# A graph kernel's hop stage: the last period as a list of its own, and the last pair as two single graphs

**Profile.** How to read it: one execution, slowest core, us unless ns; L and a number is a source line. 1 busy time by engine, 2 the same in 40 slices (tenths; PEclk the granted TensorE clock), 3 DMA queues, 4 the chain that set the end, 5 groups by cost and what they waited for, 6 DMA issues and landing times.

```text
span 1237.2 us, 36973 instructions
## 1 busy us (share of the span) xinstructions
PE 1194.1 (97%) x13418; PEld 1033.2 (84%) x13418; DVE 1004.1 (81%) x3874; ACT 811.9 (66%) x2787; POOL 631.4 (51%) x551
## 2 busy tenths in 40 slices
PE   9899999999998999999999999799999999999985
PEld 8677878778786999999999999688888888888874
DVE  7788888888884776776776775579999999999996
ACT  3688988898986222222222322688888888888883
POOL 5767877778753121121121120366667666666763
PEclk9899999999998999999999999899999999999999
DMA  5101011010000100000000000000010010001001
GB/s 187 40 28 52 28 43 37 28 52 28 28 2 1 43 1 0 0 0 0 0 0 0 0 0 9 9 11 28 28 37 28 28 41 33 28 28 37 20 19 44
DMA packets 15179, 31.78 MB, mean 26 GB/s; under 512 B 1584, under 2 KB 4400, under 8 KB 15024
## 3 DMA queue, kind: packets, MB, share of 16 engines
q1 hardware_dynamic: 12336, 25.96, 6.2%
q10 hardware_dynamic: 2688, 3.81, 0.9%
HBM read 21.38 MB, written 8.39 MB: 24 GB/s over the span
## 4 chain that ended last, share of the span: by engine, by line
PE 84%; DVE 8%; DMA 4%; issue 2%; ACT 1%; POOL 1%; DVEq 0%; POOLq 0%; SPq 0%; ACTq 0%
PE bank L1062 15%; PE bank L182 14%; PE bank L221 12%; PE bank L1359 10%; PE bank L230 6%; PE bank L243 5%; PE bank L1369 5%; PE bank L1350 4%; PE bank L518 4%; DMA xin<-x_in 4%; PE bank L479 3%; PE bank L492 3%; PE bank L214 2%; DVE stats L757 1%; PE bank L174 1%
## 5 line engine op out<-in xcount | busy, mean ns | idle before, releaser
L1092 ACT ACTIVATE hid<-bank,b_folded 128x512 f32<-128x512 f32 x128 | 88.1, 689 | 252.8 <-PE bank L182 252.8
L684 ACT ACTIVATE probs<-probs,least 128x128 f32<-128x128 f32 x512 | 198.5, 395 | 45.0 <-DVE least L786 43.0
L1271 POOL TENSOR_TENSOR h_probs<-h_probs,shares 128x512 f32<-128x512 f32 x128 | 133.1, 1040 | 178.4 <-DVE shares L1613 176.9
L1488 ACT ACTIVATE h_probs<-h_probs,h_least 128x128 f32<-128x128 f32 x512 | 198.6, 398 | 5.1 <-DVE h_least L1601 5.1
L393 POOL TENSOR_TENSOR probs<-probs,a_shares 128x512 f32<-128x512 f32 x128 | 132.2, 1042 | 50.5 <-DVE a_shares L813 50.4
L1062 PE MATMUL bank<-w_hi,hid_hi 128*128 128x256 f32 x512 | 146.5, 286 | 1.8 <-DVE hid_lo L1114 1.8
L1062 PE MATMUL bank<-w_hi,hid_lo 128*128 128x256 f32 x512 | 145.6, 284 | 0.0
L1062 PE MATMUL bank<-w_lo,hid_hi 128*128 128x256 f32 x512 | 145.4, 284 | 0.0
L1112 DVE CAST hid_hi<-hid 128x512 fp32r<-128x512 f32 x128 | 85.0, 664 | 73.7 <-ACT hid L1092 73.7
L1359 PE MATMUL bank<-h_probsT,z 128*32 128x128 f32 x4096 | 129.8, 276 | 4.7 <-DVE z L1627 3.6
L156 POOL TENSOR_SCALAR var_eps<-moments 128x4 f32<-128x4 f32 x16 | 3.6, 228 | 242.0 <-DVE moments L151 241.9
(11 more groups left out here) (141 smaller groups left out, 3545.9 us busy)
## 6 DMA issues: line engine op xcount, KB each, us to landing
xin<-x_in SPq DMA_DIRECT2D x16, 512.0 KB, 3.6
out<-y SPq DMA_DIRECT2D x32, 256.0 KB, 2.0
adj_sb<-adj_in SPq DMA_DIRECT2D x16, 256.0 KB, 3.8
h_adj_sb<-adj_in SPq DMA_DIRECT2D x16, 256.0 KB, 3.0
acts<-w ACTq DMA_DIRECT2D x2, 1024.0 KB, 11.3
rows<-vec_rows ACTq DMA_DIRECT2D x1, 640.0 KB, 6.7
acts<-wq ACTq DMA_DIRECT2D x1, 256.0 KB, 4.8
acts<-wk ACTq DMA_DIRECT2D x1, 256.0 KB, 5.0
```

What stands on the lines that cost most here:

```text
L684: last = nc.scalar.activation(probs[pair][:, j, h, :], probs[pair][:, j, h, :], ACT.Exp, scale=-1.0, bias=least[pair][:, j, h:h + 1], accu ...
L1092: nc.scalar.activation(hid[m % RING][:, :], bank[m % RING][:, :], ACT.Gelu, bias=b1_folded[:, m:m + 1]).then_inc(gelu_done, 1)
L1271: nc.gpsimd.tensor_tensor(part, part, shares[slot % 2][:, :, :].unsqueeze(3) .broadcast_to([128, PAIR, KH, N]), ALU.mult).then_inc(normali ...
L1488: last = nc.scalar.activation(probs[pair][:, j, h, :], probs[pair][:, j, h, :], ACT.Exp, scale=-1.0, bias=least[pair][:, j * H + h:j * H + ...
```

**Timings so far.**

| | us |
|---|---|
| time, median of 3 runs | 1240.72 (1240.54 to 1240.75) |
| the profiled execution's own time | 1239.1 |
| its span | 1237.2 |
| TensorE busy | 1194.1 (97%) |
| VectorE busy | 1004.1 (81%) |
| ScalarE busy | 811.9 (66%) |
| GpSimd busy | 631.4 (51%) |

**Reference program.**

```
q, k, v = x @ Wq.T + bq, x @ Wk.T + bk, x @ Wv.T + bv        # split into 8 heads
p  = softmax(where(adj == 0, -16384, q @ k.T))               # per head, 128 x 128
z  = v
repeat 4 times:  z = 0.9 * (p @ z) + 0.1 * v
y  = x + z
out = (y - mean(y)) / sqrt(var(y) + 1e-5) * gamma + beta     # over 256 features
```

**Modification.** The loop over periods ends one period earlier. What it leaves (the rest of groups 13 and 14 and all of group 15) stands in a list of its own on each engine, in another order. In it the second pair of group 15 is no longer one chain: each of its two graphs has its own chain of hops, its own PSUM bank (the pair's old bank, and one that the projections used), and its own norm and store. Group 15's pair 0 stays a pair.

```diff
-                PERIODS = range(-2, GROUPS + 2)
+                one_bank = (chain_bank[1], lin[0])
+                PERIODS = range(-2, GROUPS - 1)
+                last = GROUPS - 1
...
 # SyncE, after the stores of groups 0 to 14
+                    store(GROUPS - 1, 0)
+                    for j in (0, 1):
+                        sp.wait_ge(one_ready[j], 1)
+                        sp.dma_start(out[GROUPS - 1, :, PAIR + j, :], y[(GROUPS - 1) % 2][1][:, j, :])\
+                            .then_inc(one_stored, 16)
...
 # GpSimd
+                    z_parts(last - 1)
+                    residual(last - 1)
+                    normalise_round(last - 1, 5)
...
+                    normalise_round(last, 4)
+                    z_parts(last)
+                    normalise_round(last, 5)
+                    normalise_round(last, 6)
+                    normalise_round(last, 7)
+                    residual(last)
+                    root((last - 1) * 2 + 0)
+                    root((last - 1) * 2 + 1)
+                    root_one(0)
+                    root(last * 2 + 0)
+                    root_one(1)
...
 # TensorE
+                    def forward_one(hop, j):
+                        if hop == 0:
+                            pe.wait_ge(pt_copied, last * SLOTS + 6 + 2 * j)
+                            pe.wait_ge(z0_ready, last * 2 + 2)
+                            pe.wait_ge(z_ready[1], last * HOPS)
+                        else:
+                            pe.wait_ge(one_z[j], hop)
+                        z_ = z[1][:, j, :] if hop else z0[last % 2][:, PAIR + j, :]
+                        for half in range(KH):
+                            for c in range(4):
+                                h = 4 * half + c
+                                product = nc.tensor.matmul(
+                                    one_bank[j][D * c:D * (c + 1), half * N:(half + 1) * N],
+                                    z_[:, h * D:(h + 1) * D], probsT[1][:, 2 * j + half, c * N:(c + 1) * N],
+                                    start=True, stop=True, tile_position=(0, D * c))
+                        product.then_inc(one_fwd[j], 1)
...
+                    back(last - 1, 0, 1)
+                    forward(last - 2, 1, 3)
+                    transpose_probs(last - 1, 5)
+                    transpose_probs(last - 1, 6)
+                    transpose_probs(last - 1, 7)
+                    back(last - 2, 1, 3)
+                    forward(last - 1, 0, 2)
+                    scores(last, 1)
+                    forward(last - 1, 1, 0)
...
+                    forward(last - 1, 1, 3)
+                    forward(last, 0, 0)
+                    transpose_probs(last, 4)
+                    back(last - 1, 1, 3)
+                    transpose_probs(last, 5)
+                    back(last, 0, 0)
+                    transpose_probs(last, 6)
+                    transpose_probs(last, 7)
+                    forward_one(0, 0)
+                    forward(last, 0, 1)
+                    forward_one(0, 1)
+                    back_one(0, 0)
+                    back(last, 0, 1)
+                    back_one(0, 1)
+                    forward_one(1, 0)
...
+                    back_one(3, 0)
+                    forward_one(3, 1)
+                    back_one(3, 1)
...
 # ScalarE
+                    copy_hop(last - 1, 0, 1)
+                    exponentials(last, 1)
+                    copy_probs(last - 1, 4)
+                    copy_hop(last - 2, 1, 3)
+                    copy_probs(last - 1, 5)
+                    copy_probs(last - 1, 6)
+                    copy_probs(last - 1, 7)
+                    exponentials(last, 2)
...
 # VectorE
+                    keep_round(last, 4)
+                    mask_round(last, 4)
+                    take_hop(last - 1, 0, 2)
+                    invert_sums(last, 2)
+                    keep_round(last, 5)
+                    take_hop(last - 1, 1, 0)
+                    keep_round(last, 6)
+                    invert_sums(last, 3)
+                    mask_round(last, 5)
+                    invert_sums(last, 4)
+                    keep_round(last, 7)
+                    mask_round(last, 6)
+                    values(last, 1)
+                    take_hop(last - 1, 1, 1)
+                    final_centre(last - 2, 1)
+                    mask_round(last, 7)
...
+                    take_one(0, 0)
+                    take_hop(last, 0, 1)
+                    take_one(0, 1)
+                    final_stats(last - 1, 1)
...
+                    take_one(2, 0)
+                    final_centre(last - 1, 1)
+                    final_scale(last - 1, 1)
+                    take_one(2, 1)
+                    take_hop(last, 0, 3)
+                    take_one(3, 0)
+                    stats_one(0)
+                    final_stats(last, 0)
+                    take_one(3, 1)
+                    centre_one(0)
+                    stats_one(1)
+                    final_centre(last, 0)
+                    scale_one(0)
+                    centre_one(1)
+                    final_scale(last, 0)
+                    scale_one(1)
```

More of the change, by code:

```diff
@@ L1203, in hop_phase @@
                 y_free = [[sem(f"y_free{i}{p}") for p in range(2)] for i in range(2)]
+                one_bank = (chain_bank[1], lin[0])
+                one_fwd = [sem(f"one_fwd{j}") for j in range(PAIR)]
+                one_copied = [sem(f"one_copied{j}") for j in range(PAIR)]
+                one_back = [sem(f"one_back{j}") for j in range(PAIR)]
+                one_z = [sem(f"one_z{j}") for j in range(PAIR)]
+                one_stats = [sem(f"one_stats{j}") for j in range(PAIR)]
+                one_moments = [sem(f"one_moments{j}") for j in range(PAIR)]
+                one_var = [sem(f"one_var{j}") for j in range(PAIR)]
+                one_rstd = [sem(f"one_rstd{j}") for j in range(PAIR)]
+                one_centred = [sem(f"one_centred{j}") for j in range(PAIR)]
+                one_ready = [sem(f"one_ready{j}") for j in range(PAIR)]
+                one_stored = sem("one_stored")
                 def loaded(g, par):
                     return g * 8 + (8 if par else 16)
-                PERIODS = range(-2, GROUPS + 2)
+                PERIODS = range(-2, GROUPS - 1)
+                last = GROUPS - 1
                 @block.sync
@@ L1223, in _ @@
                     load(1, 1)
-                    for g in range(GROUPS + 2):
+                    for g in range(GROUPS + 1):
                         if g + 2 < GROUPS:
@@ L1231, in _ @@
                             store(g - 2, 1)
+                    store(GROUPS - 1, 0)
[3 more added lines that the diff above has]
+                            .then_inc(one_stored, 16)
+                    sp.wait_ge(one_stored, 16 * PAIR)
                     for par in range(2):
                         for pair in range(2):
-                            sp.wait_ge(y_free[par][pair], 16 * (GROUPS // 2))
+                            sp.wait_ge(y_free[par][pair], 16 * (GROUPS // 2 - par * pair))
                 @block.gpsimd
@@ L1281, in root, with root_one @@
                             .then_inc(rstd_ready, 1)
+                    def root_one(j):
+                        n = PAIR + j
+                        wait_apart(pool, one_moments[j], 1, pool_waits)
+                        nc.gpsimd.tensor_scalar(var_eps[:, n:n + 1], moments[:, n:n + 1, 1], EPS, None, ALU.add)\
+                            .then_inc(one_var[j], 1)
+                        pool.wait_ge(one_var[j], 1)
+                        nc.gpsimd.tensor_tensor(rstd[:, n:n + 1], var_eps[:, n:n + 1], neg_half[:, n:n + 1], ALU.pow)\
+                            .then_inc(one_rstd[j], 1)
                     for t in PERIODS:
@@ L1309, in _ @@
                             normalise_round(t, 4)
+                    z_parts(last - 1)
+                    residual(last - 1)
+                    normalise_round(last - 1, 5)
+                    normalise_round(last - 1, 6)
+                    normalise_round(last - 1, 7)
+                    normalise_round(last, 0)
+                    root((last - 2) * 2 + 0)
+                    normalise_round(last, 1)
+                    root((last - 2) * 2 + 1)
+                    normalise_round(last, 2)
+                    normalise_round(last, 3)
+                    normalise_round(last, 4)
[9 more added lines that the diff above has]
+                    root_one(1)
                 @block.tensor
@@ L1389, in back, with back_one @@
                         back_transposes(chain_bank[pair], zT[pair]).then_inc(back_ready[pair], 1)
+                    def forward_one(hop, j):
[14 more added lines that the diff above has]
+                        product.then_inc(one_fwd[j], 1)
+                    def back_one(hop, j):
+                        pe.wait_ge(one_copied[j], hop + 1)
+                        for half in range(KH):
```

(134 more changed lines are left out.)

**Estimate beforehand.** TensorE and VectorE share the bound in the hop stage, the last chains' latency in its drain; -6.0 us ahead of the last pair's first product and -0.3 behind give -6.3 us, so 1234.4 us, range 1231.0 to 1238.4.

**Effect.** The edit hardly moved the run time (-0.48%).

The changed kernel takes 1233.1 us (median of 8 runs, 1231.8 to 1236.86), the kernel before 1239.31 us (8 runs, 1238.06 to 1240.75). The ratio is 0.9952, with a 95% interval of 0.994 to 0.9965: faster by about 0.48%, which is 6.0 us by the ratio (the medians differ by 6.2).

The account below looks back on a forecast made before the run.

Parts of the forecast that it names:

- What bounds the drain: Drain: latency of the last chains bounds it; queues hold the last pair's transposes and copies apart for the group before's work.
- The last group's second scores moved up: Last group's second scores: their 1.82 us of idle before 1194.74 came from a copy behind exponentials, now ahead of them.
- Last mask and last normalisation: VectorE's masks also hold hop additions (0.69 us) and a 0.88 us pass: mask gains under 1 us, normalisation ends near 1208.
- The last pair's first product 6.0 us earlier: Last pair's four transposes follow almost together, so its first one-graph product can start near 1211.3 us instead of 1217.29.
- From there 19.6 us instead of 19.9: From the last pair's first product to the end: little won, about 19.6 us against 19.9, counted as -0.3 us.
- The price of a hop: Drain after the last pair's first product: TensorE carries about 2.9 us a hop for three chains.
- the prices of the single operations: VectorE in the drain: eight half-size additions of an estimated 0.4 us, three norms in two-pass groups of 0.88 us.
- The sum: Whole kernel: -6.0 us before the last pair's first product and -0.3 us after it, -6.3 us, so 1234.4 us.
- The way to the slower side: Group before's 2.37 us residual delays three normalisations, TensorE and VectorE wait in turn; near 1243 us; slower had chance 0.04.
- stalled hop: Term of the slower case in the drain: one hop stalled, added to the 2.37 us delay, less idle time saved.

**Why the prediction was right, and the step that was off.**

**The main cause.** The gain comes from the order of the lists, ahead of the last pair's first product. Measured from the last scores that both kernels issue alike, that product came after 36.32 us before and after 30.81 us now, and the end after 56.23 and 51.37 us. With the new lists and the last pair kept as one chain the end came after 52.01 us: 4.22 of the 4.86 us. With the old lists and the last pair split into two graphs it came after 53.40 us, 2.83 us under the kernel before, of which 0.46 us lay ahead of anything that the split touches; on top of the new lists the split adds 0.64 us, about the size of what differs between two traces of equal lists. What the order does is to fill VectorE's waits: from the last scores of all to the last hop product of the group before's second pair it was busy 13.88 of 18.24 us before, and 14.06 of 14.38 us now.

**What bounds the drain: right in the place, not in the kind of wait.** The prediction said that the queues hold the last pair's transposes and copies apart for products and hops of the group before. The trace of the kernel before shows it as one wait, and for a shared buffer rather than for a place in a list: ScalarE stood 2.37 us ahead of the first copy, until group 14's second pair had its fourth product, which reads the buffer that the copy fills. That product now starts 5.85 us earlier after the common mark (26.16 against 32.01 us). With only one addition of that chain moved back behind other VectorE work, its product came 1.15 us later and the end 2.74 us later, though the last normalisation was no later; the 1.6 us beyond the delay are products and transposes at half clock.

**The last group's second scores moved up: right.** The prediction said that their idle time came from a copy behind exponentials. They start 1.99 us earlier after the mark. With one round of exponentials put back ahead of that copy they came 1.07 us later and the end 1.00 us later; that copy also holds up the first hop product of group 14's second pair, so how much of it is the scores' own stays open. Not foreseen was the clock: in the kernel before it was 0.50 of full from 1195 to 1198 us, behind that idle time, and the scores took 2.02 us where they take 1.17 now. In the trace with the old lists and the last pair split they took 1.53 us, 0.49 less, and the group before's last product came 0.46 us earlier after the mark. From these two numbers it is an estimate that most of the scores' 0.85 us came through to that product; no run changed the clock alone.

**Last mask and last normalisation: right.** The prediction had the last mask gain under 1 us, as more additions and a norm pass now stand among the masks, and the last normalisation end near 1208 us. The mask gained nothing: it ended 23.14 us after the mark before and 23.20 now. In the clock of the kernel before the last normalisation ends at 1180.97 + 26.27 + 1.04 = 1208.28 us; it started 2.95 us earlier after the mark. The gain is in ScalarE's list: the last round's exponentials begin 23.38 us after the mark instead of 26.82.

**The last pair's first product 6.0 us earlier: right in kind, 5.5 us measured.**

**From there 19.6 us instead of 19.9: this step failed.** The prediction had the stretch from the last pair's first product to the end shrink by 0.3 us. It took 20.56 us, a loss of 0.65 us. The price of a hop held: the first graph's four products lie 8.71 us apart in all, 2.90 us a hop for a predicted 2.9, where the pair took 9.87 us before. So did the prices of the single operations (a one-graph addition 0.42 us for an estimated 0.4, a norm pass of two graphs 0.88 us). Mis-sized was what stands behind the last hop: the last additions and the norms of three chains in VectorE's one list, and the stores. From the first graph's fourth product to the end it took 11.85 us (1231.2 - 1219.35), where from the pair's fourth product it took 10.04 before (1237.2 - 1227.16). One wait of this kind in the changed kernel: the second graph's last transposes end at 1222.67, and its last addition starts at 1223.80, behind pair 0's statistics.

```profile
1222.23 0.44 PE L1465 MATMUL bank<-ident,zT 128*128 128x128 f32 x2 [0.51 <-ACT zT L1639]
...
1222.77 0.72 DVE L1810 BATCH_NORM_STATS2 stats<-y 128x6 f32<-128x256 f32 x2
...
1223.80 0.42 DVE L1845 TENSOR_TENSOR y<-bank,resid 128x256 f32<-128x256 f32 x1
```

Another part, 0.41 us, is the end itself: from the last VectorE pass to the end 2.95 us (1231.2 - 1228.25), where before it was 2.54 (1237.2 - 1234.66). Two stores of the last pair and the one before them are issued in one queue, close together. With the split in the old lists, where pair 0's store was issued by 1227.65, this stretch was 2.29 us (1234.5 - 1232.21). The last issue ends 0.95 us behind the last pass in the changed kernel (1228.26 + 0.94 - 1228.25) and 0.36 us behind it there (1230.77 + 1.80 - 1232.21), so 0.59 of the 0.66 us between the two lie ahead of the end of that issue. Another order of the stores was not tried.

**The sum.** The forecast was -6.3 us and 1234.4 us; the traces show -4.86 us behind the common mark, and the runs 1233.1 us against 1239.31. The runs alone cannot tell -4.86 from -6.3: the interval of the ratio spans 4.3 to 7.4 us. That the medians differ by 6.2 us, so close to the forecast, is in part luck, since both terms of the sum came out less favourable than forecast (5.51 for 6.0 us, and a loss of 0.65 for a gain of 0.3).

**The way to the slower side** was the 2.37 us residual of group 14 ahead of three normalisations, for a time near 1243 us. With a whole hop of 3.24 us as its stalled hop, its terms add up to 1244.5 us (1240.72 + 2.37 + 3.24 - 1.82). The delay was absorbed. The last of the three starts 4.77 us after the mark in the kernel before and 4.78 us after it in the changed one, since it waits for its sums in both. The row before:

```profile
1185.74 1.04 POOL L1271 TENSOR_TENSOR h_probs<-h_probs,shares 128x512 f32<-128x512 f32 x1 [1.06 <-DVE shares L1613]
```

The row after:

```profile
1184.61 1.04 POOL L1293 TENSOR_TENSOR h_probs<-h_probs,shares 128x512 f32<-128x512 f32 x1 [0.36 <-DVE shares L1788]
```

**What to carry to other kernels.**

A software pipeline's steady list can be a poor list for its drain: with the missing entries left out, what remains still waits in the old order, and giving the last periods an order of their own was worth 4.2 of 4.9 us here. Look for the buffer that the last unit of work shares with the unit before it; the chain that frees that buffer may end later than the work that fills it. Splitting a latency-bound chain paid where little else ran beside it (about 2.4 us here) and hardly where another chain already filled the gaps (0.64 us), so the two gains do not add up.

**What the hardware showed beyond the forecast.**

The same length of idle time did not have the same effect on TensorE's clock. After 1.82 us of idle the kernel before ran at 0.50 (1.2 GHz) from 1195 to 1198 us; after 1.83 us of idle the changed kernel's 64 products ran in 1.95 us at 1.00 (2.4 GHz); after 2.98 us the changed kernel with one addition of group 14's chain moved back ran them at 0.50 in 3.42 us. What made the difference after equal idle times stays open. In the kernel before TensorE was busy throughout while the clock rose again, to 0.86 in the stretch from 1198 to 1199 us. The Trainium skill, page "TensorE: Matmul & The Clock Gate", section "What's actually happening", says that "the default state is throttled, and activity releases the throttle"; the rise while TensorE was busy, from 0.50 to 0.86 and then 1.00 in the stretch behind it, agrees.

Half the columns did not take half the time: ScalarE's hop copy took 0.38 us for 256 columns and 0.60 for 512, VectorE's addition 0.42 and 0.69. A store of 128 KB took 2.1 us from issue to landing, one of 256 KB 2.0.
